# A graph network of three attention layers and one dot-product layer: one row buffer for all layers, another order at each layer's head, four sum buffers in the last GAT layer

## The chip, the cores and the metric

The kernel runs on one core of one Trainium2 chip. The time is the device time of one execution in microseconds. Before the change the median of 3 runs was 5872.57 us (5862.34 to 5873.54).

## What is computed

50,000 nodes with 256 features each pass a layer norm and a relu, three graph attention (GAT) layers and a residual addition, and then a second layer norm and relu, a dot-product attention layer over the graph and a residual addition. The graph of the first part has 75,000 edges: 12,500 drawn pairs in both directions and one loop per node.

```python
def _gat_layer(x, W, al, ar, b, src, dst, apply_act):
    h = (x @ W).reshape(N_NODES, HEADS, HEAD_DIM)
    el = jnp.einsum('nhd,hd->nh', h, al)
    er = jnp.einsum('nhd,hd->nh', h, ar)
    e = jax.nn.leaky_relu(el[src] + er[dst], negative_slope=NEG_SLOPE_ATTN)
    m = jax.ops.segment_max(e, dst, num_segments=N_NODES)
    ex = jnp.exp(e - m[dst])
    s = jax.ops.segment_sum(ex, dst, num_segments=N_NODES)
    a = ex / s[dst]
    out = jax.ops.segment_sum(h[src] * a[:, :, None], dst, num_segments=N_NODES)
    ...   # + b; leaky_relu with slope 0.01 in all but the last layer

# dot-product layer (8 heads of 32):
s = jnp.einsum('edh,edh->eh', q[row], k[col])
m = jax.ops.segment_max(s, row, num_segments=N)
e = jnp.exp(s - m[row])
attn = e / jax.ops.segment_sum(e, row, num_segments=N)[row]
out = jax.ops.segment_sum(attn[:, None, :] * v[col], row, num_segments=N)
return out.reshape(N, -1) @ Wo.T + bo

h = jnp.maximum(_layernorm(x), 0.0);  x = x + _L0_gnn_ref(h, ...)
h = jnp.maximum(_layernorm(x), 0.0);  x = x + _L1_gnn_ref(h, ...)   # the dot layer
```

## The kernel before

The nodes are padded and cut in blocks of 128, and 7 blocks make a batch; there are 56 batches. A block also holds the edges that end at its nodes: up to 128 edges between different nodes beside each node's own loop edge. The edges are sorted once, then the stages run one after another, each as a block of its own with its own buffers: `project("first")` (layer norm, relu, product with the first GAT weights), two of `gat_layer`, `last_gat_layer`, `project("qkv")`, `dot_layer`. All node rows between stages go through tables in device memory.

What a graph layer does for a batch, in the names of the code:

- SyncE loads the batch's own rows (`load_own`) and the walls, which mark where one node's edges end (`load_walls`). GpSimd gathers one row per edge by an indirect DMA, block by block (`gather`).
- VectorE makes a one-hot matrix of edge by node (`OneHot.make`), TensorE turns it (`OneHot.turn`), ScalarE copies it (`OneHot.copy`), and TensorE spreads the target's share of the logit over the edges with it (`spread_er`, in the dot layer `spread_q`).
- `EdgeSoftmax`: VectorE adds up the logits, TensorE turns them (`turn`), VectorE runs two scans for the maximum (`scan_forward` L719, `scan_back`) and lowers by it, ScalarE exponentiates, two more scans give the sums, TensorE turns them back (`turn_back` L757), and VectorE inverts (`invert` L763) and makes the weights.
- For each block: VectorE weighs the gathered rows (`weigh` L1253 in the last layer); TensorE sums them by node in PSUM (`add_up` L1354, L1358, L1360 there: messages, x of the residual, and bias); VectorE weighs the node's own row (`weigh_own` L1261) and adds it to the sum (`average` L1267). In the other layers the average is then turned, activated and multiplied by the next weights on TensorE, and stored.

The order on each engine is written out by hand. `over_batches` calls `first()`, the head, and then `batch(a, after)` for each batch, 52 in a loop and 4 behind it. In `batch`, `ahead(weigh, a, b, 3, after)` runs weigh three blocks ahead of block b, across the border of batches, `ahead(add_up, a, b, 2, after)` the sum two ahead, and the steps of the softmax of the next two batches stand between the blocks at fixed b. Engines meet by counted semaphores. In the last layer `p_sum` has two PSUM buffers, used by blocks in turn:

```python
pe.wait_ge(messages, n + 1)
pe.wait_ge(averaged, n + (AHEAD - 1))
nc.tensor.matmul(p_sum[q][:, 0:ROW], hot.rows[:, a.s, b, :], rows[:, a.s, b, 0, :], ...
```

The gathered rows of a block stand in `rows`, which each layer allocates and clears anew with VectorE, since an edge slot that holds no edge must hold a number: `dve.memset(rows[:], 0.0)` in `first()`, with SyncE's first `load_own` and GpSimd's first `gather` behind it (`rows_clear`). The last layer clears `x_rows` as well (L1271, then `rows`, L1272). In `project`, VectorE clears `xin` (L1558) and SyncE's first loads wait for it (`zeroed`).

## Time and profile before

| | |
|---|---|
| median of 3 runs | 5872.57 us |
| the profiled execution, its own time | 5867.43 us |
| its span | 5865.7 us |
| its mean granted clock of TensorE | 0.965 |
| busy over the span | TensorE 87%, VectorE 82%, ScalarE 35%, GpSimd 29% |

The tables and rows are of one profiled execution, whose span is the time from the first to the last instruction. PE is TensorE, PEld its loading of weights, DVE VectorE, ACT ScalarE, POOL GpSimd, SP SyncE; SPq is the issuing of SyncE's DMAs. In a row of a timeline stand start and duration in us, engine, line, operation, output<-inputs, shapes and count, and in brackets how long the engine was idle before it and who released it. In a row of windows stand the stretch, its length, the busy time and count of PE, PEld, DVE, ACT and POOL, the granted clock (1.00 is 2.4 GHz, 0.50 is 1.2 GHz), the busy share of the DMA engines and GB/s. In a row of waits stand the waiter, the releaser, us in total, times, and the longest. "x3" behind a DMA or matmul counts instructions. Of the stages: the layers of the graph begin with an entry at about 820, 1724, 2627 and 4746 us, the projections at 297 and 3541 us.

### The profile page before, as it was taken

What the parts mean: (1) busy time and instruction counts of PE and PEld (TensorE: products, weight loads), DVE (VectorE), ACT (ScalarE), POOL (GpSimd) and SP (SyncE); (2) the same over time, 40 slices, a digit from 0 to 9 for tenths busy, and PEclk for the clock granted to TensorE, in tenths of its full rate; (3) what the DMA queues carried; (4) which work ended last, traced back from release to release, by engine and by line L of the source; (5) the groups of instructions that cost most, each with busy time, mean ns of one, the idle gap of its engine ahead of it and who ended that gap; (6) DMA issues with size and microseconds to landing.
All of it is one profiled execution on the core that took longest, in us unless ns stands there. A gap on an engine that the chain in (4) does not pass through costs nothing. (4 is left out here: it accounts for less than half of the span.)

```text
span 5865.7 us, 110305 instructions
## 1 busy us (share of the span) xinstructions
PE 5129.1 (87%) x24194; PEld 3596.2 (61%) x24194; DVE 4824.4 (82%) x14485; ACT 2054.5 (35%) x6836; POOL 1684.9 (29%) x1602
## 2 busy tenths in 40 slices
PE   0189979999979999987888887999999959999999
PEld 0056657777757777764555554555555536667766
DVE  7667759999978999986877876777777769999998
ACT  0067745555545555541111102222222212222222
POOL 0100024444424444425454530000000024334442
PEclk9999979999989999998999998999999979999999
DMA  0056645454534545536677764555555447777775
GB/s 18 15 191 210 210 141 158 156 161 156 156 122 138 157 155 162 157 115 192 211 217 221 214 187 151 177 177 177 177 177 177 164 167 253 250 239 256 249 249 183
DMA packets 927974, 1032.28 MB, mean 176 GB/s; under 512 B 77344, under 2 KB 845256, under 8 KB 927824
## 3 DMA queue, kind: packets, MB, share of 16 engines
q1 hardware_dynamic: 839504, 898.82, 47.1%
q0 software_dynamic: 88320, 131.95, 7.5%
q14 instruction: 116, 0.95, 0.0%
q8 instruction: 34, 0.56, 0.0%
HBM read 743.14 MB, written 418.35 MB: 198 GB/s over the span
## 5 line engine op out<-in xcount | busy, mean ns | idle before, releaser
L855 POOL DMA_INDIRECT gat_rows<-table,gat_place x784 | 811.0, 1034 | 1501.4 <-DVE gat_place L900 659.2
L1652 PE MATMUL qkv_product<-w_qkv,qkv_hidden_t 128*128 128x256 f32 (+1 forms) x3136 | 1081.6, 488 | 0.0
L1722 POOL DMA_INDIRECT dot_rows<-kv_table,dot_place x392 | 424.5, 1083 | 1891.9 <-issue 1382.2
L1051 PE MATMUL gat_p_next<-kept_w_gat,gat_mean_t 128*128 128x280 f32 x3136 | 881.8, 404 | 0.0
L1652 PEld LDWEIGHTS qkv_product<-w_qkv,qkv_hidden_t 128*128 128x128 f32 x3136 | 566.7, 191 | 231.7 <-issue 188.3
L1051 PEld LDWEIGHTS gat_p_next<-kept_w_gat,gat_mean_t 128*128 128x128 f32 x3136 | 578.3, 191 | 150.7 <-DVE gat_mean_t L944 41.0
L1542 DVE TENSOR_TENSOR qkv_rows<-qkv_product,b_qkv_row 128x256 f32<-128x256 f32 (+1 forms) x784 | 399.9, 552 | 275.2 <-PE qkv_product L1652 272.6
L1180 POOL DMA_INDIRECT gat_rows<-table,gat_place x392 | 425.3, 1085 | 484.9 <-DVE gat_x_rows L1267 314.4
L1033 PE MATMUL gat_p_sum<-gat_rows,gat_onehot 128*128 128x264 f32 x1568 | 505.0, 404 | 20.5 <-DVE gat_rows L921 3.6
L1105 ACT ACTIVATE gat_mean_t<-gat_p_mean,kept_b_col 128x128 f32<-128x128 f32 x1568 | 494.4, 372 | 47.5 <-PE gat_p_mean L1042 41.0
L1114 ACT COPY gat_out_rows<-gat_p_next 128x264 f32<-128x264 f32 x784 | 296.5, 378 | 608.4 <-PE gat_p_next L1051 608.4
L1652 PE MATMUL first_product<-kept_w_gat,first_hidden_t 128*128 128x280 f32 x1568 | 441.5, 404 | 0.0
L1953 PE MATMUL dot_p_next<-kept_w_o,dot_mean_t 128*128 128x256 f32 x1568 | 412.9, 387 | 13.4 <-DVE dot_x_rows L1841 13.3
L1354 PE MATMUL gat_p_sum<-gat_rows,gat_onehot 128*128 128x264 f32 x784 | 294.9, 460 | 98.8 <-DVE gat_x_rows L1267 87.2
L937 DVE TENSOR_TENSOR gat_mean<-gat_p_sum,gat_rows 128x256 f32<-128x256 f32 x784 | 330.7, 422 | 28.9
L944 DVE SCALAR_TENSOR_TENSOR gat_mean_t<-gat_mean_t 128x256 f32<-128x256 f32 x784 | 326.3, 416 | 23.5 <-ACT gat_mean_t L1105 8.6
L808 ACT COPY gat_onehot_t<-gat_p_turn 128x512 f32<-128x512 f32 x336 | 178.9, 533 | 463.0 <-PE gat_p_turn L801 463.0
L1953 PEld LDWEIGHTS dot_p_next<-kept_w_o,dot_mean_t 128*128 128x128 f32 x1568 | 290.4, 193 | 79.0 <-issue 27.4
L929 DVE SCALAR_TENSOR_TENSOR gat_rows<-gat_p_sum,gat_rows 128x256 f32<-128x256 f32 x784 | 320.8, 409 | 2.0 <-PE gat_p_sum L1033 2.0
L921 DVE TENSOR_TENSOR gat_rows<-gat_rows,gat_weight 128x256 f32<-128x256 f32 x784 | 317.1, 405 | 0.2 <-issue 0.2
L1042 PE MATMUL gat_p_mean<-kept_ident,gat_mean 128*128 128x128 f32 x1568 | 310.5, 280 | 1.6 <-ACT gat_mean_t L1105 1.6
L1642 PEld LDWEIGHTS qkv_turned<-kept_ident,qkv_hidden 128*128 128x128 f32 x784 | 106.3, 142 | 312.6 <-issue 270.1
(260 smaller groups left out, 9719.4 us busy)
## 6 DMA issues: line engine op xcount, KB each, us to landing
gat_rows<-table SPq DMA_DIRECT2D x168, 896.0 KB, 5.3
table<-gat_out_rows SPq DMA_DIRECT2D x112, 924.0 KB, 4.3
kv_table<-qkv_rows SPq DMA_DIRECT2D x56, 1792.0 KB, 9.4
table<-first_rows SPq DMA_DIRECT2D x56, 924.0 KB, 4.2
q_table<-qkv_rows SPq DMA_DIRECT2D x56, 924.0 KB, 4.3
dot_q_rows<-q_table SPq DMA_DIRECT2D x56, 924.0 KB
x<-gat_x_rows SPq DMA_DIRECT2D x56, 896.0 KB, 5.0
dot_rows<-kv_table SPq DMA_DIRECT2D x56, 896.0 KB, 9.6
```

Source lines behind the costliest of these rows:

```text
L855: pool.indirect_dma_start(rows[:, a.s, b, 0, :], None, table_in, bass.IndirectOffsetOnAxis(place[:, a.s, b:b + 1], 0), bounds_check=N - 1, ...
L929: dve.scalar_tensor_tensor(out=v, in0=p_sum[q][:, F:ROW].unsqueeze(2).to_broadcast([P, HEADS, HD]), scalar=1.0, in1=v, op0=ALU.add, op1=AL ...
L937: dve.tensor_tensor(mean[:, q], p_sum[q][:, 0:F], rows[:, a.s, b, 1, 0:F], ALU.add).then_inc(averaged, 1)
L944: dve.scalar_tensor_tensor(out=v, in0=v, scalar=SLOPE_ACT, in1=v, op0=ALU.mult, op1=ALU.max).then_inc(activated, 1)
L1033: nc.tensor.matmul(p_sum[q][:, 0:ROW], hot.rows[:, a.s, b, :], rows[:, a.s, b, 0, :], start=True, stop=True).then_inc(summed, 1)
L1051: last = nc.tensor.matmul(p_next[q][:, 0:WCOLS], mean_t[:, ring(a, b), c, :], k.w_gat[:, layer + 1, c, :], start=(c == 0), stop=(c == 1))
L1105: last = nc.scalar.activation(mean_t[:, ring(a, b), c, :], p_mean[:, c * P:(c + 1) * P], ACT.Identity, bias=k.b_col[:, layer, c:c + 1])
L1180: pool.indirect_dma_start(rows[:, a.s, b, 0, :], None, table_in, bass.IndirectOffsetOnAxis(place[:, a.s, b:b + 1], 0), bounds_check=N - 1, ...
L1542: last = dve.tensor_tensor(rows[m][:, a.q, b, 0:cols], product[m][r][:, 0:cols], bias, ALU.add)
L1652: last = nc.tensor.matmul(product[m][out][:, 0:cols], hidden_t[:, r, c, :], w[:, c, :], start=(c == 0), stop=(c == 1))
L1722: pool.indirect_dma_start(rows[:, a.s, b, 0:KV], None, kv_table, bass.IndirectOffsetOnAxis(place[:, a.s, b:b + 1], 0), bounds_check=N - 1, ...
L1953: nc.tensor.matmul(p_next[:, 0:F], mean_t[:, ring(a, b), c, :], k.w_o[:, c, :], start=(c == 0), stop=False)
```

## The change

It does four things.

1. `k.rows` is one tile of 14784 numbers a partition, allocated behind the sorting. GpSimd clears it once, in the block of the first projection. `gat_layer`, `last_gat_layer` and `dot_layer` take their `rows` as views of it. The memsets of `rows`, of `x_rows` and of `xin` are gone, and with them the waits of SyncE, GpSimd and VectorE for `rows_clear` and `zeroed`. In the dot layer the nodes' own V rows get a tile of their own (`own_v`).
2. In the heads of the four graph layers the weighing, sums and averages of batch 0 stand ahead of the softmax of batch 1, on VectorE, TensorE and ScalarE.
3. The last GAT layer has four sum buffers (`SUMS`), which blocks use in turn; TensorE's wait for a free buffer looks four blocks back, not two.
4. There the sum is issued three blocks ahead, not two, and weigh four, not three; `weigh_own` and `average` stay as they are.

```diff
-        rows = s.sb("rows", [P, RG, BATCH, 2, ROW])
+        rows = k.rows[:].rearrange("p (s b j c) -> p s b j c", s=RG, b=BATCH, j=2)
...
-                dve.memset(rows[:], 0.0).then_inc(rows_clear, 1)
-                dve.wait_ge(rows_clear, 1)
                 dve.sem_inc(averaged, AHEAD)
...
                         shares(a)
-                a = Batch(0, 0)
-                for b in range(4):
-                    weigh(a, b)
-                for b in range(3):
-                    weigh_own(a, b)
-                    average(a, b)
-                leak(a, 0)
+                        for b in range(4):
+                            weigh(a, b)
+                        for b in range(3):
+                            weigh_own(a, b)
+                            average(a, b)
+                        leak(a, 0)
...
-                    a = Batch(0, h)
-                    for g in range(2):
-                        hot.turn(pe, a, g)
-                        spread_er(a, g)
-                    soft.turn(pe, a)
-                    if h == 0:
-                        soft.turn_back(pe, a)
-                a = Batch(0, 0)
+                a, then = Batch(0, 0), Batch(0, 1)
+                for g in range(2):
+                    hot.turn(pe, a, g)
+                    spread_er(a, g)
+                for g in range(2):
+                    hot.turn(pe, then, g)
+                soft.turn(pe, a)
+                for g in range(2):
+                    spread_er(then, g)
+                soft.turn_back(pe, a)
                 for b in range(3):
                     add_up(a, b)
                 for b in range(2):
                     turn_mean(a, b)
+                soft.turn(pe, then)
...
 
+SUMS = 4
...
+        p_sum = [s.ps(f"p_sum{i}", [P, 512]) for i in range(SUMS)]
...
-                dve.memset(x_rows[:], 0.0)
-                dve.memset(rows[:], 0.0).then_inc(rows_clear, 1)
-                dve.wait_ge(rows_clear, 1)
                 dve.sem_inc(averaged, AHEAD)
...
-                a = Batch(0, 0)
-                for b in range(3):
-                    weigh(a, b)
-                weigh_own(a, 0)
-                average(a, 0)
+                        for b in range(4):
+                            weigh(a, b)
+                        weigh_own(a, 0)
+                        average(a, 0)
...
-                    ahead(weigh, a, b, 3, after)
+                    ahead(weigh, a, b, 4, after)
...
-                pe.wait_ge(averaged, n + (AHEAD - 1))
-                nc.tensor.matmul(p_sum[q][:, 0:ROW], hot.rows[:, a.s, b, :], rows[:, a.s, b, 0, :],
+                pe.wait_ge(averaged, n + (AHEAD + 1 - SUMS))
+                nc.tensor.matmul(sums(a, b)[:, 0:ROW], hot.rows[:, a.s, b, :], rows[:, a.s, b, 0, :],
...
             def first():
-                for h in range(2):
-                    a = Batch(0, h)
-                    for g in range(2):
-                        hot.turn(pe, a, g)
-                        spread_er(a, g)
-                    soft.turn(pe, a)
-                    if h == 0:
-                        soft.turn_back(pe, a)
-                a = Batch(0, 0)
-                for b in range(2):
+                a, then = Batch(0, 0), Batch(0, 1)
+                for g in range(2):
+                    hot.turn(pe, a, g)
+                    spread_er(a, g)
+                for g in range(2):
+                    hot.turn(pe, then, g)
+                soft.turn(pe, a)
+                for g in range(2):
+                    spread_er(then, g)
+                soft.turn_back(pe, a)
+                for b in range(3):
                     add_up(a, b)
+                soft.turn(pe, then)
...
-                    ahead(add_up, a, b, 2, after)
+                    ahead(add_up, a, b, 3, after)
...
         @block.sync
         def _(sp):
-            sp.wait_ge(zeroed, 1)
...
             def first():
 
-                dve.memset(xin[:], 0.0).then_inc(zeroed, 1)
...
+        if er is not None:
+            @block.gpsimd
+            def _(pool):
+                pool.memset(k.rows[:], 0.0).then_inc(cleared, 1)
+                pool.wait_ge(cleared, 1)
...
-        rows = s.sb("rows", [P, RG, BATCH, 3 * F])
+        rows = k.rows[:, 0:RG * BATCH * KV].rearrange("p (s b c) -> p s b c", s=RG, b=BATCH)
...
             def load_own(a):
-                sp.dma_start(rows[:, a.s, :, KV:3 * F],
...
-                for h in range(3):
-                    a = Batch(0, h)
-                    for g in range(2):
-                        hot.turn(pe, a, g)
-                    for b in range(BATCH if h < 2 else 5):
-                        spread_q(a, b)
-                    if h < 2:
-                        soft.turn(pe, a)
-                    if h == 0:
-                        soft.turn_back(pe, a)
-                a = Batch(0, 0)
+                a, then, last = (Batch(0, h) for h in range(3))
+                for g in range(2):
+                    hot.turn(pe, a, g)
+                for b in range(BATCH):
+                    spread_q(a, b)
+                for g in range(2):
+                    hot.turn(pe, then, g)
+                for b in range(2):
+                    spread_q(then, b)
+                soft.turn(pe, a)
+                soft.turn_back(pe, a)
                 for b in range(3):
                     add_up(a, b)
                 for b in range(2):
                     turn_mean(a, b)
+                for b in range(2, BATCH):
+                    spread_q(then, b)
+                soft.turn(pe, then)
+                for g in range(2):
+                    hot.turn(pe, last, g)
+                for b in range(5):
+                    spread_q(last, b)
...
         sort_edges(nc, k, src, dst, (by_dst, by_src))
+        k.rows = s.sb("rows", [P, RG * BATCH * 2 * ROW])
```

The new order of TensorE at the head of the last GAT layer. There `gat2_p_turn` are the turned one-hots, `gat2_p_er` the spread logits, `gat2_p_soft` the softmax's turns (from `trio`: forward, from `powers`: back) and `gat2_p_sum0` the first sum buffer. Before:

```order
L801 MATMUL gat2_p_turn<-kept_ident,gat2_onehot 128x128 x4
L1344 MATMUL gat2_p_er<-kept_er,gat2_onehot_t 128x16 x4
L801 MATMUL gat2_p_turn<-kept_ident,gat2_onehot 128x128 x3
L1344 MATMUL gat2_p_er<-kept_er,gat2_onehot_t 128x16 x3
L713 MATMUL gat2_p_soft<-kept_ident,gat2_trio 56x128 x3
L757 MATMUL gat2_p_soft<-kept_ident,gat2_powers 128x56 x3
L801 MATMUL gat2_p_turn<-kept_ident,gat2_onehot 128x128 x4
L1344 MATMUL gat2_p_er<-kept_er,gat2_onehot_t 128x16 x4
L801 MATMUL gat2_p_turn<-kept_ident,gat2_onehot 128x128 x3
L1344 MATMUL gat2_p_er<-kept_er,gat2_onehot_t 128x16 x3
L713 MATMUL gat2_p_soft<-kept_ident,gat2_trio 56x128 x3
L1354 MATMUL gat2_p_sum0<-gat2_rows,gat2_onehot 128x264
```

After:

```order
L801 MATMUL gat2_p_turn<-kept_ident,gat2_onehot 128x128 x4
L1343 MATMUL gat2_p_er<-kept_er,gat2_onehot_t 128x16 x4
L801 MATMUL gat2_p_turn<-kept_ident,gat2_onehot 128x128 x3
L1343 MATMUL gat2_p_er<-kept_er,gat2_onehot_t 128x16 x3
L801 MATMUL gat2_p_turn<-kept_ident,gat2_onehot 128x128 x7
L713 MATMUL gat2_p_soft<-kept_ident,gat2_trio 56x128 x3
L1343 MATMUL gat2_p_er<-kept_er,gat2_onehot_t 128x16 x7
L757 MATMUL gat2_p_soft<-kept_ident,gat2_powers 128x56 x3
L1353 MATMUL gat2_p_sum0<-kept_rows,gat2_onehot 128x264
L1357 MATMUL gat2_p_sum0<-gat2_x_rows,kept_ident 128x256
L1359 MATMUL gat2_p_sum0<-kept_b2_parts,kept_ones_b 128x256
L1353 MATMUL gat2_p_sum1<-kept_rows,gat2_onehot 128x264
```

The second batch's one-hots are turned ahead of the first batch's logits, and the sums of batch 0 come ahead of the second batch's turn of logits, not behind it.

The end of that head and the entry of the loop, on TensorE as well; the branch rows are the loop's entry. Before:

```order
L1354 MATMUL gat2_p_sum1<-gat2_rows,gat2_onehot 128x264
L1358 MATMUL gat2_p_sum1<-gat2_x_rows,kept_ident 128x256
L1360 MATMUL gat2_p_sum1<-kept_b2_parts,kept_ones_b 128x256
L653 UNCONDITIONAL_BRANCH
L653 ISA
L1353 REGISTER_ALU
L1354 MATMUL gat2_p_sum0<-gat2_rows,gat2_onehot 128x264
L1358 MATMUL gat2_p_sum0<-gat2_x_rows,kept_ident 128x256
```

After:

```order
L1353 MATMUL gat2_p_sum2<-kept_rows,gat2_onehot 128x264
L1357 MATMUL gat2_p_sum2<-gat2_x_rows,kept_ident 128x256
L1359 MATMUL gat2_p_sum2<-kept_b2_parts,kept_ones_b 128x256
L713 MATMUL gat2_p_soft<-kept_ident,gat2_trio 56x128 x3
L653 UNCONDITIONAL_BRANCH
L653 ISA
L1352 REGISTER_ALU
L1353 MATMUL gat2_p_sum3<-kept_rows,gat2_onehot 128x264
```

The head now fills three buffers, and the loop starts with the fourth, where it started again with the first.

TensorE in the head of the dot layer, where `dot_p_q` are the spread q rows and `dot_p_mean` the turned averages. Before:

```order
L801 MATMUL dot_p_turn<-kept_ident,dot_onehot 128x128 x7
L1928 MATMUL dot_p_q<-dot_q_rows,dot_onehot_t 128x264 x7
L713 MATMUL dot_p_soft<-kept_ident,dot_trio 56x128 x3
L757 MATMUL dot_p_soft<-kept_ident,dot_powers 128x56 x3
L801 MATMUL dot_p_turn<-kept_ident,dot_onehot 128x128 x7
L1928 MATMUL dot_p_q<-dot_q_rows,dot_onehot_t 128x264 x7
L713 MATMUL dot_p_soft<-kept_ident,dot_trio 56x128 x3
L801 MATMUL dot_p_turn<-kept_ident,dot_onehot 128x128 x7
L1928 MATMUL dot_p_q<-dot_q_rows,dot_onehot_t 128x264 x5
L1936 MATMUL dot_p_sum<-dot_rows,dot_onehot 128x264 x3
L1944 MATMUL dot_p_mean<-kept_ident,dot_mean 128x128 x4
```

After:

```order
L801 MATMUL dot_p_turn<-kept_ident,dot_onehot 128x128 x7
L1930 MATMUL dot_p_q<-dot_q_rows,dot_onehot_t 128x264 x7
L801 MATMUL dot_p_turn<-kept_ident,dot_onehot 128x128 x7
L1930 MATMUL dot_p_q<-dot_q_rows,dot_onehot_t 128x264 x2
L713 MATMUL dot_p_soft<-kept_ident,dot_trio 56x128 x3
L757 MATMUL dot_p_soft<-kept_ident,dot_powers 128x56 x3
L1938 MATMUL dot_p_sum<-kept_rows,dot_onehot 128x264 x3
L1946 MATMUL dot_p_mean<-kept_ident,dot_mean 128x128 x4
L1930 MATMUL dot_p_q<-dot_q_rows,dot_onehot_t 128x264 x5
L713 MATMUL dot_p_soft<-kept_ident,dot_trio 56x128 x3
L801 MATMUL dot_p_turn<-kept_ident,dot_onehot 128x128 x7
```

The second batch's seven turns and two of its spreads now stand ahead of the first batch's turn of logits (L713), and the sums and turned averages of batch 0 stand ahead of the rest of the second batch.

## Rows read from the trace of the kernel before

**Rows 1.** Windows of the last and the second GAT layer's loops (columns above).

```profile
2688.10:3462.50 774.40, 683.71 (x3170) 437.97 (x3169) 618.66 (x1887) 86.00 (x204) 389.64 (x358) 0.96 0.70 214
...
1000.00:1050.00 50.00, 49.53 (x279) 39.62 (x279) 47.28 (x148) 28.08 (x104) 24.47 (x24) 1.00 0.47 148
```

**Rows 2.** Waits in the last GAT layer's loop, 2760 to 3480 us.

```profile
DVE gat_inverse L763 <- PE gat_p_soft L757: 91.5, 47, 2.1
...
PE gat_p_sum L1354 <- DVE gat_x_rows L1267: 75.5, 183, 0.8
```

**Rows 3.** One line of the source, L763, in the last GAT layer.

```profile
L763 DVE RECIPROCAL gat_inverse<-gat_p_soft x51: 507/508/509, 2692.7 to 3451.4; 128x56 f32<-128x56 f32 x51
```

**Rows 4.** Timeline of a clean batch, last GAT layer.

```profile
2995.29 0.51 DVE L763 RECIPROCAL gat_inverse<-gat_p_soft 128x56 f32<-128x56 f32 x1 [1.94 <-PE gat_p_soft L757]
...
3001.43 0.41 DVE L719 TENSOR_TENSOR_SCAN gat_run_max<-gat_walls,gat_p_soft 56x128 f32<-56x128 f32 x1
...
3003.51 0.41 DVE L1253 TENSOR_TENSOR gat_rows<-gat_rows,gat_weight 128x256 f32<-128x256 f32 x1
...
3006.85 0.30 PEld L1354 LDWEIGHTS gat_p_sum<-gat_rows,gat_onehot 128*128 128x128 f32 x2 [0.38 <-DVE gat_x_rows L1267]
...
3008.13 0.97 PEld L1344 LDWEIGHTS gat_p_er<-kept_er,gat_onehot_t 128*128 128x128 f32 x8
...
3008.94 0.40 PEld L801 LDWEIGHTS gat_p_turn<-kept_ident,gat_onehot 128*128 128x128 f32 x3
...
3009.50 0.26 PEld L757 LDWEIGHTS gat_p_soft<-kept_ident,gat_powers 56*128 56x128 f32 x3 [0.17 <-issue]
...
3009.93 0.51 DVE L763 RECIPROCAL gat_inverse<-gat_p_soft 128x56 f32<-128x56 f32 x1 [1.95 <-PE gat_p_soft L757]
...
3016.07 0.41 DVE L719 TENSOR_TENSOR_SCAN gat_run_max<-gat_walls,gat_p_soft 56x128 f32<-56x128 f32 x1
```

**Rows 5.** Windows of that layer: one stretch at low clock, one clean batch.

```profile
2894.00:2897.00 3.00, 3.00 (x9) 1.77 (x9) 1.64 (x4) 0.00 (x0) 2.23 (x2) 0.50 0.19 51
...
2999.52:3014.17 14.65, 12.91 (x63) 8.26 (x63) 12.10 (x38) 1.68 (x4) 7.64 (x7) 1.00 0.73 220
```

**Rows 6.** Timeline of the first projection's entry.

```profile
297.76 1.28 ACT L1589 ACT_TABLE_LOAD   x1 [297.76 <-PEq L68]
...
305.31 0.40 SPq L607 DMA_DIRECT2D first_xin<-in_x  x1
```

**Rows 7.** Timeline of the first GAT layer's head.

```profile
820.00 3.42 SPq L690 DMA_DIRECT2D gat_walls<-walls  x4
...
835.33 1.01 SPq L868 DMA_DIRECT2D gat_rows<-table  x2
...
863.33 0.21 DVE L905 TENSOR_TENSOR gat_logit<-gat_rows,gat_p_er 128x56 f32<-128x56 f32 x1 [5.54 <-ACT gat_logit L1096]
```

**Rows 8.** Timeline of the last GAT layer's head.

```profile
2627.52 3.24 SPq L690 DMA_DIRECT2D gat_walls<-walls  x4
...
2638.16 12.38 DVE L1272 MEMSET gat_rows<- 128x14784 f32 x1 [3.03 <-issue]
...
2650.56 1.61 SPq L1193 DMA_DIRECT2D gat_rows<-table  x3
...
2678.84 0.21 DVE L1237 TENSOR_TENSOR gat_logit<-gat_rows,gat_p_er 128x56 f32<-128x56 f32 x1 [5.54 <-ACT gat_logit L1397]
```

**Rows 9.** Timeline of the dot layer's head.

```profile
4746.93 3.31 SPq L690 DMA_DIRECT2D dot_walls<-walls  x4
...
4768.45 1.00 SPq L1735 DMA_DIRECT2D dot_rows<-kv_table  x2
...
4792.47 0.49 PE L713 MATMUL dot_p_soft<-kept_ident,dot_trio 128*56 128x128 f32 x3 [1.70 <-DVE dot_trio L706]
...
4796.66 1.11 PE L801 MATMUL dot_p_turn<-kept_ident,dot_onehot 128*128 128x128 f32 x4
...
4800.53 0.42 DVE L1804 TENSOR_TENSOR dot_rows<-dot_rows,dot_p_q 128x256 f32<-128x256 f32 x1 [2.62 <-ACT dot_own_logit L2001]
```

120 lines of the change are left out of this document (64 added, 56 removed).

## The prediction

> **What bounds the kernel now.** I read the windows of a loop of each kind first, then the waits of the last GAT layer's loop, then one of its batches on the timeline, and last the heads of the layers. In the loop of the second GAT layer TensorE is busy for 49.53 of 50 us, with VectorE at 47.28 [rows 1]; the change alters nothing inside that loop, nor in the first layer's, the dot layer's or the two projections'. In the last GAT layer's loop no engine is full: of 774.40 us TensorE is busy for 683.71 and VectorE for 618.66, and DMA stands at 0.70 [rows 1]. The reader is to see two waits there that form a ring [rows 2]: TensorE waits at L1354 for the averages of L1267, which free one of two sum buffers (183 times in 47 batches, 75.5 us), and VectorE waits at L763 for TensorE's L757 in each batch (91.5 us in 47 batches, 1.9 each). The heads are another kind of place: there DMAs are held back by a clearing of buffers, and every engine then waits for them.
>
> **The loop of the last GAT layer, before.** L763 runs once a batch. Between its first and last of 51 starts lie 3451.4 − 2692.7 = 758.7 us, so a batch takes 758.7 / 50 = 15.17 us on average [rows 3]. A clean batch takes 3009.93 − 2995.29 = 14.64 us [rows 4]. The difference, 0.53 us a batch, is the clock: in some stretches TensorE's granted clock is 0.50, which is its level of 1.2 GHz, and in the clean batch 1.00, which is 2.4 GHz [rows 5]; TensorE waited often in both. In the clean batch TensorE is busy for 12.91 us and VectorE for 12.10 [rows 5], so 14.64 is set by the ring. It reads so [rows 4]: an add_up at 3006.85 had waited 0.38 us for an average; 1.28 us later TensorE starts the eight spreads of er (3008.13), at 3008.94 three turns, at 3009.50 the turn back, and at 3009.93 VectorE may invert, after 1.95 us of idling.
>
> **Four sum buffers.** Nothing is added to either engine: the same instructions run, add_up is issued three blocks ahead in place of two and weigh four in place of three. With four buffers an add_up waits for an average four blocks back, which is long done when it comes up. What it still needs is weigh of its own block, and its place in TensorE's order. I follow the ring that is left, in durations of the clean batch [rows 4]:
> - inverse to the next running maximum, VectorE's row of work: 3016.07 − 3009.93 = 6.14 us;
> - running maximum to the weigh that the third add_up from there needs: 3003.51 − 3001.43 = 2.08, and 0.41 for itself, 2.49 together;
> - on TensorE that add_up, 3008.13 − 3006.85 = 1.28, the three turns of the next one-hots, 3009.50 − 3008.94 = 0.56, and one more add_up, 1.28;
> - the spread of er, the other turns and the turn back up to the inverse: 3009.93 − 3008.13 = 1.80.
>
> The sum is 6.14 + 2.49 + 1.28 + 0.56 + 1.28 + 1.80 = 13.55, say 13.6 us, where there were 14.64: 1.04 less. What is late next is VectorE's own row with a short wait, and TensorE's 12.91 right behind it. The 0.53 of clock dips is the unknown. They stand in stretches where TensorE is held up, and there will be fewer of these; but it still idles 0.7 us a batch. If they stay, the batch takes 14.13 and 53 batches give 1.04 × 53 = 55 us; if they go, 13.6 and (15.17 − 13.6) × 53 = 83. I take 13.8, nearer to the end without dips as the clean batches are most: (15.17 − 13.8) × 53 = 73 us. The ends of this term are 0, if a wait for something else takes the place of the one removed, and (15.17 − 12.91) × 53 = 120, if only TensorE's work is left.
> The Trainium skill, "TensorE: Matmul & The Clock Gate", section "A second HAM failure mode: psum-queue depth-cycling", tells of a kernel in which cycling through PSUM banks made the engine idle briefly between groups of matmuls, and the clock swing between its two levels. Here both appear together, with clock 0.50 in one window and 1.00 in another [rows 5] and two buffers in turn. By that rule deeper buffers remove the swings, and the saving would be the 83 us, the total 10 us lower.
>
> **The clearing in the heads.** VectorE loses its memsets (its own time there hides nothing else), and the DMAs that waited for them are issued right behind the walls.
> - Both projections: the first load waits for L1558 and starts at 305.31. Without it, it can start when the block is entered, about where ScalarE's table load stands, 297.76 [rows 6]: 7.5 us each, 15 together. The second is the same code on another source, and its memset the same tile; I price it alike. The lower end is the memset's duration itself, some 6.0 each.
> - GAT layers 0 and 1: the own loads are issued at 835.33, and will be behind the walls, which end at 820.00 + 3.42 = 823.42: 11.9 us earlier [rows 7]. Does the rest move with them? The first add of logits comes at 863.33, 28.00 after the own loads; in the last GAT layer it comes at 2678.84, 28.28 after its 2650.56 [rows 7, 8]. With clearings of different length ahead of them the two agree to 0.3 us, so the head hangs on this start. 2 × 11.9 = 23.8.
> - Last GAT layer: 2650.56 − (2627.52 + 3.24) = 19.8 us [rows 8].
> - Dot layer: 4768.45 − (4746.93 + 3.31) = 18.2 us [rows 9]; the q rows are asked for just before the walls and will then share the DMA engines with these loads, so I take 16 (ends 12 and 18).
>
> Together 15 + 23.8 + 19.8 + 16 = 74.6.
> New is a memset of the same 14784 elements a partition on GpSimd, beside the first projection, where GpSimd has no other work and 500 us pass before a gather. VectorE needed 12.38 us for that size [rows 8]; even five times that would be hidden. It costs nothing unless it holds up VectorE at the projection's start, up to 6 us, the time by which it would outlast the first loads (12.4 from entry, against about 6). The Trainium skill, "SBUF — State Buffer", section "Who interferes with whom", says that a VectorE instruction in a two-port mode and a GpSimd one shut each other out for their whole length, which a tensor_scalar there could meet; no row of before has the two together. By that rule the first projection gives about 2 of its 7.5, and the total is 6 us higher.
> The separate tile for the dot layer's own V rows, and the waits dropped on all three queues, change no duration: same sizes, same engines.
>
> **The head's order.** VectorE idles 5.54 us for the first spreads of er of the second batch, in GAT 0 as in the last layer [rows 7, 8], waiting for ScalarE's copy of them. The change sets batch 0's weighing, sums and averages ahead of the second softmax, so this work fills the gap, and the first sums no longer stand behind the second softmax. I take the gap and a little for TensorE's earlier entry: 6 each in GAT 0 and 1 (ends 4 and 7.3), 12. In the last layer three add_ups, not two, come ahead of the second batch's turn, and if TensorE stands at 1.2 GHz there, each takes twice 1.28, 2.6 us; I take 4.5 (2 to 8). In the dot layer a wait of 2.62 us at L1804 (4800.53) goes [rows 9]. Against that, batch 0's turn at 4792.47, which had waited only 1.70 for VectorE, now comes behind the second batch's one-hot turns and two products, which took from 4796.66 to about 4800.53, 3.9 us [rows 9]. So that one is worth nothing, between −2 and +2.6. Sum 16.5.
>
> **The sum.** 73 + 74.6 + 16.5 = 164. The profiled execution took 5867.43 us, its span 5865.7, 2 us less; 5867.4 − 164 = 5703. The median of the three runs, 5872.57, is 5 us above the profiled one, and the middle of the changed kernel's runs is to be compared with it; with these 5 and 2 for rounding, my forecast is 5710 us.
>
> **Rivals.**
> 1. *The buffers give nothing.* The ring closes over another link, for instance weigh in VectorE's order, and the loop keeps 15.17. For it: VectorE's row from inverse to inverse holds 12.10 us of work with small dependency waits among it, and DMA at 0.70 may be late now and then. Against it: TensorE's waits at L1354 name the averages. Then only the heads remain, 91 us: 5782 in the median of runs.
> 2. *TensorE alone is left and stays at 2.4 GHz.* The loop takes 12.91 a batch; 120 + 91 = 211 us: 5661. Against it is that VectorE's 12.10 must fit beside it without a wait, which the sum above doesn't give.
> 3. *The heads give half.* In the last layer's head VectorE waited 3.03 us with "issue" between the memsets of L1271 and L1272 [rows 8]: it had nothing to execute. The memsets may have covered such starting costs on all engines, which then stand bare, and DMAs issued earlier meet the stores of the stage before. Against it are the 28.00 and 28.28 us. Then 45 of the 91 are lost: 5755.
> 4. *Slower.* In the last layer the first add_ups run at half clock and TensorE, which leaves the head at 1.2 GHz, doesn't come up in the loop, as work is now handed to it evenly with a short wait in each block. Its work of 12.91 would take 25.8, 10.7 more than 15.17 per batch. It decides from 164 / (25.8 − 13.8) = 14 batches spent so, of 53; at all 53 the time would be about 6340. Against it: the clean batch had waits as well, and its clock was 1.00.
> 5. *The change doesn't do what it says*, as when the add_ups still wait for averages because VectorE's weigh_own stays one block ahead: that is the first rival's time.
>
> **Chances.** The forecast, anything from 5680 to 5745, 0.62; rival 1 with 5, 0.10; rival 2, 0.10; rival 3, 0.15; rival 4, 0.03. The range of 8 in 10 runs from 5668, between the forecast's lower end and rival 2, to 5768, half-way from rival 3 to rival 1, and leaves out rival 1, rival 4 and half of rival 2. A change of 0.2%, 12 us, is what a measurement here can tell. All cases but rival 4 are faster by more: 0.96 faster, 0.01 the same, 0.03 slower.
>
> **What would show it.** In the changed trace: starts of L763's successor in the last layer 13.6 to 14.1 us apart, its wait for the turn back below 1 us (before 1.95), no wait of TensorE for averages; own loads right behind the walls in each head; GpSimd's memset near 300, done by 315, with VectorE not idle beyond the loads; the 5.54 gap gone. The forecast is wrong if that period is over 14.6 or under 13.2, or if the first add of logits comes more than 30 us behind the own loads.

## The result, and where the time went

The changed kernel takes 5671.11 us in the median of 4 runs (5665.28 to 5672.51), the one before 5873.06 us in the median of 4 (5862.34 to 5876.12): 0.9657 of it, 95% interval 0.9641 to 0.9674, 202 us less. The forecast was 5710 with a range of 5668 to 5768: the time lies in the range, 3 us above its lower end, and outside the 5680 to 5745 to which the forecast alone had given 0.62. By the time alone, rival 2 with its 5661 is nearer; only the trace tells the two apart. The profiled execution took 5672.27 us, its span 5670.2, which is 195.5 less than the span before. Here is where these 195.5 us lie. A stage is counted from its entry to the next one's: for a graph layer the entry is the first load of walls, for a projection ScalarE's table load, and the last stage ends with the span.

| stage | before | after | saved | forecast |
|---|---|---|---|---|
| first projection | 522.2 | 515.8 | 6.4 | 7.5 |
| GAT layer 0 | 903.5 | 881.4 | 22.1 | 17.9 |
| GAT layer 1 | 904.0 | 880.8 | 23.2 | 17.9 |
| last GAT layer | 914.6 | 802.5 | 112.2 | 97.3 |
| second projection | 1204.8 | 1197.3 | 7.5 | 7.5 |
| dot layer | 1118.8 | 1094.6 | 24.2 | 16 |
| sum | | | 195.6 | 164 |

The row of the dot layer is the least sure. Its loop, which the change leaves alone, took 991.0 us from the third inverse to the last before and 992.3 after, but between 984.2 and 996.3 in the profiled executions of the other kernels below; from its entry to the third inverse it took 96.8 us before and 71.3 after.

**The loop of the last GAT layer.** The row of L763 in the source view of the kernel after, which answers to [rows 3]:

```profile
L763 DVE RECIPROCAL gat_inverse<-gat_p_soft x50: 506/507/508, 2642.6 to 3311.8; 128x56 f32<-128x56 f32 x50
```

50 inverses from 2642.6 to 3311.8 are 669.2 / 49 = 13.66 us a batch, where there were 15.17. The waits of the same loop, after (waiter <- releaser: us in total, times, longest), which answer to [rows 2]:

```profile
PE gat_p_sum L1353 <- DVE kept_rows L1256: 66.5, 99, 0.9
...
DVE gat_inverse L763 <- PE gat_p_soft L757: 47.1, 50, 2.4
```

TensorE waits for averages no more; what is left is a wait for weighed rows, 99 times, two a batch. (The row of its weight loads still names the average as releaser, 50 times. But for the sum that starts at 3004.33 in the batch below, the last average had ended at 3003.56, and the weighing of its rows at 3004.20.) VectorE's wait at the inverse has fallen from 1.9 to 0.9 us. A clean batch of the kernel after on the timeline, which answers to [rows 4]:

```profile
2997.38 0.51 DVE L763 RECIPROCAL gat_inverse<-gat_p_soft 128x56 f32<-128x56 f32 x1 [0.57 <-PE gat_p_soft L757]
...
3003.48 0.40 DVE L719 TENSOR_TENSOR_SCAN gat_run_max<-gat_walls,gat_p_soft 56x128 f32<-56x128 f32 x1
...
3005.56 0.41 DVE L1256 TENSOR_TENSOR kept_rows<-kept_rows,gat_weight 128x256 f32<-128x256 f32 x1
...
3006.09 0.71 PE L1353 MATMUL gat_p_sum<-kept_rows,gat_onehot 128*128 128x264 f32 x2 [0.41 <-DVE kept_rows L1256]
...
3007.37 0.66 PE L801 MATMUL gat_p_turn<-kept_ident,gat_onehot 128*128 128x128 f32 x4
...
3007.87 0.61 PE L1353 MATMUL gat_p_sum<-kept_rows,gat_onehot 128*128 128x264 f32 x2
...
3009.05 1.06 PE L1343 MATMUL gat_p_er<-kept_er,gat_onehot_t 128*128 x8
...
3010.42 0.39 PE L757 MATMUL gat_p_soft<-kept_ident,gat_powers 56*128 56x56 f32 x3
...
3010.85 0.51 DVE L763 RECIPROCAL gat_inverse<-gat_p_soft 128x56 f32<-128x56 f32 x1 [0.81 <-PE gat_p_soft L757]
```

The reader can add up the ring here: from the inverse to the running maximum 6.10 (3003.48 − 2997.38); from there to the weighing at 3005.56 2.08, and 0.41 for itself; 0.12 until TensorE's sum starts at 3006.09, which had waited 0.41 us for it; 1.28 for that sum, 0.50 for the turns, 1.18 for one more sum (3009.05 − 3007.87); 1.80 to the next inverse. That is 13.47, and it must be, since each link starts where the last one ends. What shows a closed ring is that both its hand-overs are waited for: TensorE's sum for the weighing (0.41 us), VectorE's inverse for TensorE (0.81 us). The forecast had 13.55 with the same links, each within 0.12 us.

Not all batches are clean. Four windows of the kernel after (stretch, length, busy time and count of PE, PEld, DVE, ACT, POOL, then granted clock, DMA share, GB/s): the loop; 1.5 us shortly ahead of a fall of the clock; the same 1.5 us of the batch before, which no fall followed; 1.5 us behind the fall:

```profile
2650.00:3280.00 630.00, 568.00 (x2864) 381.09 (x2863) 557.83 (x1711) 78.08 (x185) 354.99 (x324) 0.99 0.79 241
...
2729.43:2730.93 1.50, 0.59 (x3) 0.53 (x4) 1.47 (x6) 0.00 (x0) 1.17 (x2) 1.00 0.23 62
...
2715.93:2717.43 1.50, 0.57 (x4) 0.49 (x4) 1.47 (x5) 0.00 (x0) 1.17 (x2) 1.00 0.25 68
...
2732.43:2733.93 1.50, 1.50 (x4) 0.76 (x3) 1.47 (x5) 0.00 (x0) 0.76 (x1) 0.50 0.92 320
```

TensorE was busy for 0.59 of 1.5 us ahead of the fall, at clock 1.00, and then ran at 0.50, 1.2 GHz. But one batch earlier it was busy for 0.57 us in the same place, and the clock stayed at 1.00: such a stretch, of 0.57 or 0.58 us, stands in every batch of this loop, and what sets off the fall in one of them these rows don't show. A batch with a fall takes 15.02 to 15.04 us. Between 2642.6 and 3311.8 six of 49 batches are of this kind, where before 18 of 54 took 16.0 us or more. The mean clock of the loop is 0.99; of [rows 1] it was 0.96.

**The heads.** The timeline of the kernel after in the first GAT layer's head, with the first add of logits (or first product with q) of the last GAT and the dot layer behind the dots, answers to [rows 7 to 9]:

```profile
813.60 0.39 DVE L897 COPY gat_place<-kept_index 128x7 int32<-128x7 int32 x4 [9.73 <-PEq L68]
...
813.69 3.50 SPq L690 DMA_DIRECT2D gat_walls<-walls  x4
...
814.79 1.07 POOL L853 DMA_INDIRECT kept_rows<-table,gat_place  x1 [504.56 <-DVE gat_place L897]
...
817.23 4.96 SPq L866 DMA_DIRECT2D kept_rows<-table  x4
...
829.05 0.21 DVE L902 TENSOR_TENSOR gat_logit<-kept_rows,gat_p_er 128x56 f32<-128x56 f32 x1 [12.07 <-DMA kept_rows<-table,gat_place]
...
2591.90 0.21 DVE L1240 TENSOR_TENSOR gat_logit<-kept_rows,gat_p_er 128x56 f32<-128x56 f32 x1 [12.50 <-DMA kept_rows<-table,gat_place]
...
4590.72 0.42 DVE L1809 TENSOR_TENSOR kept_rows<-kept_rows,dot_p_q 128x256 f32<-128x256 f32 x1 [11.52 <-DMA kept_rows<-kv_table,dot_place]
```

And rows of the kernel before that did not stand ahead of the prediction, the first places and the first gather of layer 0 and the same three first uses of gathered rows:

```profile
835.45 0.32 DVE L900 COPY gat_place<-kept_index 128x7 int32<-128x7 int32 x3
...
836.64 1.33 POOL L855 DMA_INDIRECT gat_rows<-table,gat_place  x1 [582.02 <-DVE gat_place L900]
...
850.80 0.21 DVE L905 TENSOR_TENSOR gat_logit<-gat_rows,gat_p_er 128x56 f32<-128x56 f32 x1 [11.69 <-DMA gat_rows<-table,gat_place]
...
2666.31 0.21 DVE L1237 TENSOR_TENSOR gat_logit<-gat_rows,gat_p_er 128x56 f32<-128x56 f32 x1 [12.25 <-DMA gat_rows<-table,gat_place]
...
4785.08 0.42 DVE L1804 TENSOR_TENSOR dot_rows<-dot_rows,dot_p_q 128x256 f32<-128x256 f32 x1 [12.03 <-DMA dot_rows<-kv_table,dot_place]
```

Counted from the entry, the first use of gathered rows comes at 15.36 us (829.05 − 813.69), where it came at 30.80; in the last layer at 16.01 (2591.90 − 2575.89), from 38.79; in the dot layer at 15.09 (4590.72 − 4575.63), from 38.15. In every row it waits for the gather, whose DMA reads the places (`gat_place`, `dot_place`), not for own loads. The gather itself starts 1.10 us after the entry, from 16.64. It is released by the places, which VectorE makes: in the kernel before they stood behind VectorE's own memset (835.45), now they are made at the entry (813.60).

**The first projection.** Its entry on the timeline of the kernel after answers to [rows 6]:

```profile
297.81 0.40 SPq L607 DMA_DIRECT2D first_xin<-in_x  x1
...
297.81 12.42 POOL L1638 MEMSET kept_rows<- 128x14784 f32 x1 [43.07 <-POOLq L68]
...
305.95 4.30 DVE L1526 TENSOR_SCALAR first_rstd<-first_mv 128x7 f32<-128x7 f32 x1
...
310.28 0.21 ACT L1590 ACTIVATE first_rstd<-first_rstd 128x7 f32<-128x7 f32 x1 [11.12 <-DVE first_rstd L1526]
```

The loads start 7.5 us sooner. But the tensor_scalar of L1526, 0.17 us in the kernel before, takes 4.30 and ends at 310.25; GpSimd's memset ends at 297.81 + 12.42 = 310.23. ScalarE waits for the tensor_scalar. So the stage saves 6.4 us, 1.1 less than the loads.

### The profile page after: what moved, and what is told of

The parts are those of the page before. It is cut to its first block and busy times, and to the rows that moved or that the text cites. A ratio compares the mean times of both kernels' runs of the same rounds, so it can differ in the third digit from the quotient of the medians.

```text
span 5670.2 us, 110294 instructions
## 1 busy us (share of the span) xinstructions
PE 5069.1 (89%) x24194; PEld 3575.3 (63%) x24194; DVE 4747.4 (84%) x14478; ACT 2058.8 (36%) x6836; POOL 1701.6 (30%) x1603
## 5 line engine op out<-in xcount | busy, mean ns | idle before, releaser
L853 POOL DMA_INDIRECT kept_rows<-table,gat_place x784 | 812.4, 1036 | 1393.1 <-DVE gat_mean L934 643.6
L1728 POOL DMA_INDIRECT kept_rows<-kv_table,dot_place x392 | 424.4, 1083 | 1852.3 <-DVE dot_place L1800 1254.3
L1184 POOL DMA_INDIRECT kept_rows<-table,gat_place x392 | 428.3, 1093 | 377.7 <-DVE gat_x_rows L1270 180.1
L1027 PE MATMUL gat_p_sum<-kept_rows,gat_onehot 128*128 128x264 f32 x1568 | 504.5, 404 | 20.6 <-DVE kept_rows L918 3.1
L934 DVE TENSOR_TENSOR gat_mean<-gat_p_sum,kept_rows 128x256 f32<-128x256 f32 x784 | 330.6, 422 | 28.9
L941 DVE SCALAR_TENSOR_TENSOR gat_mean_t<-gat_mean_t 128x256 f32<-128x256 f32 x784 | 325.1, 415 | 19.4 <-ACT gat_mean_t L1101 4.0
L1353 PE MATMUL gat_p_sum<-kept_rows,gat_onehot 128*128 128x264 f32 x784 | 273.2, 431 | 73.8 <-DVE kept_rows L1256 73.6
L926 DVE SCALAR_TENSOR_TENSOR kept_rows<-gat_p_sum,kept_rows 128x256 f32<-128x256 f32 x784 | 321.0, 409 | 2.0 <-PE gat_p_sum L1027 2.0
L918 DVE TENSOR_TENSOR kept_rows<-kept_rows,gat_weight 128x256 f32<-128x256 f32 x784 | 318.3, 407 | 0.0
```

The source lines that it names most:

```text
L853: pool.indirect_dma_start(rows[:, a.s, b, 0, :], None, table_in, bass.IndirectOffsetOnAxis(place[:, a.s, b:b + 1], 0), bounds_check=N - 1, ...
L926: dve.scalar_tensor_tensor(out=v, in0=p_sum[q][:, F:ROW].unsqueeze(2).to_broadcast([P, HEADS, HD]), scalar=1.0, in1=v, op0=ALU.add, op1=AL ...
L934: dve.tensor_tensor(mean[:, q], p_sum[q][:, 0:F], rows[:, a.s, b, 1, 0:F], ALU.add).then_inc(averaged, 1)
L941: dve.scalar_tensor_tensor(out=v, in0=v, scalar=SLOPE_ACT, in1=v, op0=ALU.mult, op1=ALU.max).then_inc(activated, 1)
L1184: pool.indirect_dma_start(rows[:, a.s, b, 0, :], None, table_in, bass.IndirectOffsetOnAxis(place[:, a.s, b:b + 1], 0), bounds_check=N - 1, ...
L1728: pool.indirect_dma_start(rows[:, a.s, b, 0:KV], None, kv_table, bass.IndirectOffsetOnAxis(place[:, a.s, b:b + 1], 0), bounds_check=N - 1, ...
```

## Experiments

Two theories stood after the comparison. The *ring theory*: four buffers turn the ring of the averages into one through the weighing, 13.47 us long, and this gives 83 us whatever the rest does; the heads hang on the gathers, and everything else of the gain is there. The rival: the heads gave what was forecast, with the own loads as their cause, and the loop the rest.

**Two sum buffers in the changed kernel.**

```diff
-SUMS = 4
+SUMS = 2
...
-                    ahead(weigh, a, b, 4, after)
+                    ahead(weigh, a, b, 3, after)
...
-                    ahead(add_up, a, b, 3, after)
+                    ahead(add_up, a, b, 2, after)
```

(The head of the last layer weighs three blocks and sums two, accordingly.)

> The changed kernel with the last GAT layer's loop put back: two sum buffers, sums two blocks ahead, weighing three ahead. Ring theory: the loop's period returns from 13.66 to 15.2 us on average (clean batches 14.64), 53 x 1.57 = 83 us are lost, 5671 becomes about 5754, and what is left of the gain, 118 us, is the heads and the projections. Rival (the heads gave only the 91 us that were forecast, and the buffers the rest): 5782, with first inverses in the heads no earlier than the 11.9 us of the own loads.

Measured: 5758.57 us (5752.16 to 5763.43), ratio to the kernel before 0.981 (0.9793 to 0.9828). Its waits in the loop are those of [rows 2] again:

```profile
PE gat_p_sum L1353 <- DVE gat_x_rows L1270: 78.2, 187, 0.8
...
DVE gat_inverse L763 <- PE gat_p_soft L757: 95.3, 49, 2.1
```

So 110 us of the gain stay without the buffers. Forecast for the heads and projections were 91, and the rival's 5782 is not reached. From the third inverse to the last the loop takes 806.9 us, where the changed kernel takes 721.0.

**Four sum buffers in the kernel before.**

```diff
-        p_sum = [s.ps(f"p_sum{i}", [P, 512]) for i in range(2)]
+        p_sum = [s.ps(f"p_sum{i}", [P, 512]) for i in range(4)]
...
-                pe.wait_ge(averaged, n + (AHEAD - 1))
+                pe.wait_ge(averaged, n + (AHEAD + 1 - 4))
...
-                    ahead(add_up, a, b, 2, after)
+                    ahead(add_up, a, b, 3, after)
```

(And weigh four ahead; the buffer's number goes by block modulo four, and the head weighs four blocks and sums three.)

> The kernel before with only the last GAT layer's loop changed: four sum buffers, sums three ahead, weighing four ahead; clearing and head order as before. Ring theory: period 13.46 clean, a gain of about 83 us, 5873 becomes about 5790; its sum with the gain of the two-buffer kernel is the whole 202. Rival (the loop profits from the earlier head or from the row buffer too): under 60 us gained, or a period above 14.

Measured: 5786.59 us (5781.28 to 5787.72), ratio 0.9857 (0.984 to 0.9873), 82 us less than the 5868.76 us that the kernel before took beside it. The loop's waits are the new ones without any of the other changes:

```profile
PE gat_p_sum L1354 <- DVE gat_rows L1253: 64.2, 96, 0.9
...
DVE gat_inverse L763 <- PE gat_p_soft L757: 46.4, 49, 2.4
```

82 and 110 make 192, near the whole: beside the same 5868.76 the changed kernel's 5671.11 is 198 less. So the two parts are independent but for a rest of 6 us, which is no more than the spread of the runs. In this kernel's trace the loop takes 722.5 us from the third inverse to the last, 1.5 more than in the changed kernel.

**Four buffers with the old depth.** Is it the buffers, or that sums and weighing are issued further ahead?

```diff
-                    ahead(weigh, a, b, 4, after)
+                    ahead(weigh, a, b, 3, after)
...
-                    ahead(add_up, a, b, 3, after)
+                    ahead(add_up, a, b, 2, after)
```

(The head of the last layer weighs three blocks and sums two, accordingly; `SUMS` stays at 4.)

> The changed kernel with four sum buffers, but in the last GAT layer's loop sums only two blocks ahead and weighing three, as before. Buffer theory: the same ring of 13.47 us is left, since the turn back stands behind a sum whose weighing is at the same place of VectorE's row; 5671 within 10 us. Rival (the depth of the lookahead gives part of it): a period between 13.8 and 14.6, up to 60 us slower.

Measured: 5670.08 us (5663.86 to 5676.05), ratio 0.966 (0.9644 to 0.9676), the same as the changed kernel. L763 in seven clean batches on end, source view:

```profile
L763 DVE RECIPROCAL gat_inverse<-gat_p_soft x7: 506/508/508, 2856.6 to 2937.4; 128x56 f32<-128x56 f32 x7
```

(2937.4 − 2856.6) / 6 = 13.47 us, and from the third inverse to the last it is 721.0 us, as in the changed kernel. The buffers give the whole gain of the loop; the greater depth gives nothing.

**One-hots made at another block.** If the ring is right, it names its next link to shorten: VectorE's row from the inverse to the weighing holds the making of one-hots, 1.08 us, which nobody there waits for.

```diff
-                    if b == 4 and after >= 3:
+                    if b == 1 and after >= 3:
                         hot.make(dve, a.plus(3))
```

> The changed kernel with one step of VectorE moved in the last GAT layer's loop: the one-hots of the third batch ahead are made at block 1 of a batch, where VectorE idles 0.6 to 0.9 us for the turn back, and not at block 4, between the inverse and the weighing that TensorE waits for. Ring theory: the ring of 13.47 us loses that step's 1.08 us and gets back about 0.3 at the inverse, so the period comes to 12.7 by the ring and to about 13.0 by TensorE's work, 0.5 us less a batch, 25 us in all: about 5645. Rival (VectorE's whole row bounds the loop, wherever a step stands): 13.47 again, 5671; or slower, if the inverse is late by the full 1.08.

Measured: 5624.75 us (5617.17 to 5629.98), ratio 0.9582 (0.9566 to 0.9598), 46 us less than the changed kernel. Source view of L763 over 17 inverses, waits and window of its loop:

```profile
L763 DVE RECIPROCAL gat_inverse<-gat_p_soft x17: 494/507/508, 2805.8 to 3008.6; 128x56 f32<-128x56 f32 x17
```

```profile
PE gat_p_sum L1353 <- DVE kept_rows L1256: 21.7, 53, 0.4
...
DVE gat_inverse L763 <- PE gat_p_soft L757: 0.8, 1, 0.8
```

```profile
2650.00:3280.00 630.00, 605.95 (x3091) 405.67 (x3090) 596.47 (x1840) 84.01 (x199) 354.40 (x344) 1.00 0.85 260
```

(3008.6 − 2805.8) / 16 = 12.68 us a batch, against 12.7 by the ring. The wait at the inverse has gone, and TensorE is busy for 605.95 of 630 us with the clock at 1.00 throughout. With that wait gone the ring is not the only limit: VectorE's own row without it is 13.47 − 0.81 = 12.66 us, the same figure, and this run can't tell the two apart. From the third inverse to the last the layer takes 670.2 us, 50.8 less than the changed kernel; the spans of the two profiled executions differ by 55.2 and the medians by 46.

The expectation was 25 us, since it took TensorE's 12.91 us of [rows 5] as a floor of 13.0. That floor was false: 605.95 us in 630 / 12.68 = 49.7 batches are 12.2 us a batch. A clean batch of the changed kernel shows the same, with as many matmuls as the window of [rows 5]:

```profile
2997.38:3010.85 13.47, 12.13 (x63) 8.15 (x64) 12.05 (x38) 1.70 (x5) 7.93 (x8) 1.00 0.80 246
```

63 matmuls count 12.13 us of busy time here and 12.91 in the clean batch of before, where TensorE stood idle six times and not twice. So a busy time taken where an engine is often held up is more than its work.

**The head order of before, in all four layers.** The edit puts the old `first()` of TensorE, VectorE and ScalarE back, as in the diff above read backwards; the last layer's head still fills three buffers.

> The changed kernel with the head order of before in all four graph layers; row buffer and four sums stay. Order theory: each GAT layer's second inverse comes 6.9, 6.9 and about 4 us later after its entry, the dot layer's 2.6, and the stages end so much later: about +19 us, 5690. Rival (with the clearing gone the order no longer matters, or matters only in the head and is made up in the loop): +0 to +5 us.

Measured: 5690.12 us (5687.34 to 5694.43), ratio 0.9693 (0.9677 to 0.971), 19 us more than the changed kernel. Counted from the entry, the second inverse comes at 42.3, 44.0, 42.8 and 55.7 us in the four layers, where the changed kernel has it at 37.1, 36.5, 38.2 and 53.6: 5.1, 7.5, 4.7 and 2.1 us, 19.4 together. The single figures are less sure than their sum: in the other kernels with the new order the same inverse comes at 35.9 to 37.5, 36.2 to 37.1, 36.0 to 39.2 and 53.3 to 54.6 us. All of them lie below the old order's. What the head loses is not made up later.

**The head order of before, in the dot layer alone.**

> The changed kernel with the head order of before in the dot layer alone. Head theory: its second inverse comes 2.2 us later after the entry of the layer, and the stage ends 0 to 2.5 us later: 5671 to 5674. Rival of the forecast (the new order is worth nothing or costs up to 2 us there, as the sums stand behind two more products): 5669 to 5671.

Measured: 5674.57 us (5671.02 to 5677.19), ratio 0.9664 (0.9648 to 0.968). Time alone cannot tell 2 us apart here. The trace can: the second inverse comes at 4633.45 − 4577.86 = 55.59 us after the entry, and at 53.55 in the changed kernel. So the new order is worth 2.0 us to the dot layer's head, with 1.0 to 2.3 by the spread above, and the forecast had allowed up to 2.6.

**Own rows loaded ahead of walls.**

```diff
             def first():
-                for h in range(RG):
-                    soft.load_walls(sp, Batch(0, h))
                 for h in range(RG):
                     load_own(Batch(0, h))
+                for h in range(RG):
+                    soft.load_walls(sp, Batch(0, h))
```

> The changed kernel with SyncE's first loads in the other order in the four graph layers: own rows ahead of walls, so own rows start 3.3 to 3.4 us sooner. Theory A, on which the forecast of the heads stood (the head hangs on the start of the own loads): each first inverse 3.3 us sooner, 13 us in all, 5658. Theory B (it hangs on the gathers, which stand in GpSimd's queue and wait only for their places): first inverses within 0.5 us of the changed kernel's, no gain in all (5671), or a small loss, where the walls come too late for the first scan.

Measured: 5676.35 us (5669.22 to 5681.33), ratio 0.9667 (0.965 to 0.9683), no gain. Layer 0's head on the timeline:

```profile
814.98 5.24 SPq L866 DMA_DIRECT2D kept_rows<-table  x4
...
816.07 1.07 POOL L853 DMA_INDIRECT kept_rows<-table,gat_place  x1 [505.07 <-DVE gat_place L897]
...
830.22 0.21 DVE L902 TENSOR_TENSOR gat_logit<-kept_rows,gat_p_er 128x56 f32<-128x56 f32 x1 [11.96 <-DMA kept_rows<-table,gat_place]
...
832.71 0.41 DVE L719 TENSOR_TENSOR_SCAN gat_run_max<-gat_walls,gat_p_soft 56x128 f32<-56x128 f32 x1 [1.39 <-DMA gat_walls<-walls]
```

The own loads stand first now, at the entry, yet the first add of logits comes 830.22 − 814.98 = 15.24 us after it, against 15.36, and the walls are late for the first scan by 1.39 us. The first inverse comes at 21.4, 21.3 and 21.6 us in the three GAT layers, where the changed kernel has it at 21.3, 21.4 and 21.9. So the head doesn't hang on the own loads (theory A). That it hangs on the gathers (theory B) is not tested by a run that moves them alone; it rests on the releaser in the rows, and on the shifts: from before to after the gather came 15.5 us sooner in GAT layer 0, 23.0 in the last and 22.8 in the dot layer, the first use 15.4, 22.8 and 23.1.

**The clearing put off.**

```diff
+                pool.wait_ge(scaled, 2)
                 pool.memset(k.rows[:], 0.0).then_inc(cleared, 1)
```

> The changed kernel with GpSimd's clearing of the row buffer put off until the first projection has scaled its second batch. Shared-port theory: the first tensor_scalar of the projection takes 0.2 us, not 4.30, it hands on about 4 us sooner, of which 1.2 reach the end of the stage (7.5 earlier loads against 6.3 earlier next stage), so the entry of the first layer comes at 812.5, not 813.7; a later tensor_scalar is stretched up to 12 us, hidden or not. Rival (the 4.30 us are VectorE's wait for the statistics, whatever GpSimd does): the same instruction takes over 4 us again, nothing is gained.

Measured: 5676.83 us (5668.13 to 5680.39), ratio 0.9672 (0.9658 to 0.9687), which is not clear of the changed kernel. Timeline:

```profile
306.33 0.17 DVE L1526 TENSOR_SCALAR first_rstd<-first_mv 128x7 f32<-128x7 f32 x1
...
313.48 12.42 POOL L1639 MEMSET kept_rows<- 128x14784 f32 x1 [58.47 <-DVE first_shift L1533]
...
321.94 3.99 DVE L1526 TENSOR_SCALAR first_rstd<-first_mv 128x7 f32<-128x7 f32 x1
```

The first tensor_scalar is short again, and the one that meets the memset takes 3.99 us: 321.94 + 3.99 = 325.93, and the memset ends at 313.48 + 12.42 = 325.90. VectorE's instruction is held until GpSimd's ends, to 0.03 us, in both places. Not all of VectorE's work is: in this trace its copies out of PSUM and its batch statistics ran beside the memset in 0.42 us each, as they do without it. But the gain failed to come: from first load to first walls the projection takes 519.1 us, where the changed kernel takes 515.9 (813.69 − 297.81). Inside the loop the hold is dearer than at its start.

**The clearing in 28 pieces.**

```diff
-                pool.memset(k.rows[:], 0.0).then_inc(cleared, 1)
+                for i in range(28):
+                    pool.memset(k.rows[:, i * 528:(i + 1) * 528], 0.0).then_inc(cleared, 1)
```

> The changed kernel with GpSimd's one clearing of 14784 numbers a partition cut into 28 of 528, one behind another. Shared-port theory: a tensor_scalar then waits at most for the piece that is running, about 0.45 us, if it gets in between two pieces; the first one takes under 0.7 us in place of 4.30, the first layer is entered about 1.2 us sooner after the projection's first load (514.7 us, as before the change, and not 515.9), 1 us in 5671. Rival (the pieces follow so closely that VectorE doesn't get in): 4 us again.

Measured: 5671.93 us (5670.55 to 5672.31), ratio 0.9667 (0.9654 to 0.968). Timeline:

```profile
297.75 13.53 POOL L1639 MEMSET kept_rows<- 128x528 f32 x28 [43.05 <-POOLq L68]
...
305.86 0.61 DVE L1526 TENSOR_SCALAR first_rstd<-first_mv 128x7 f32<-128x7 f32 x1
```

The tensor_scalar gets in between two pieces, in 0.61 us. The stage takes 811.4 − 297.7 = 513.7 us from first load to walls, 2.2 less than in the changed kernel (the expectation was 1.2); in the time of the whole kernel this can't be seen.

**Both together: a version that beats both kernels.**

> The changed kernel with the one-hots made at block 1 in the last GAT layer's loop and the clearing in 28 pieces. Theory: the two gains add, 5671 - 46 - 1 = 5624, period 12.66 us in that loop. Rival (the 46 us were partly a lucky phase of TensorE's clock, which was 1.00 through that loop): some batches at 1.5 us more, 5630 to 5640.

Measured: 5616.45 us (5613.14 to 5620.73), ratio 0.9571 (0.9558 to 0.9584): 251 us below the 5867.60 of the kernel before beside it. The loop's clock is 1.00 over 630 us in this run as well, and from the third inverse to the last that layer takes 669.9 us, so its gain was no luck of one execution. Whether 5616 against 5625 is the pieces or the difference between two sets of runs is left open; both medians' own runs spread over 8 to 13 us.

## The prediction, step by step

1. **What bounds the kernel: right.** The first two GAT layers' loops, the projections' and the dot layer's didn't change: from the third inverse to the last, GAT layer 0 took 803.5 us before (1698.18 − 894.64) and 803.9 after (1669.89 − 866.04).
2. **Four buffers, the ring: right in its links, 13.55 against 13.47.** The mean in the loop was put at 13.8 and is 13.66. (One reading of its lines was off: the 0.38 us ahead of the sum at 3006.85 is idle time of the weight loads; TensorE itself had stood idle for less than 0.2, and the sum doesn't use it.) Between the third inverse and the last the layer saves 804.3 − 721.0 = 83 us against 73 forecast. The term was undersized by 10 us, 0.20 a batch: over these 53 batches the mean went from 804.3 / 53 = 15.18 to 721.0 / 53 = 13.60, against 13.8 forecast. Of that, 0.08 are the ring's, 0.06 the clock's (0.25 us of falls a batch forecast, 13.66 − 13.47 = 0.19 measured), and the other 0.06 come from the last three batches, of which the final one took only 11.58. The Trainium skill, "TensorE: Matmul & The Clock Gate", section "A second HAM failure mode: psum-queue depth-cycling", tells of an engine that idles briefly between groups of matmuls and a clock that swings with it, and the trace agrees in that. That deeper buffers would end the swings was my step from it, and it failed: with four buffers the falls became a third as frequent, but stayed (clock 0.50 in the window above). They went only when the one-hots were moved, which touches no buffer and takes TensorE's wait for weighed rows from 66.5 to 21.7 us. In a clean batch TensorE stands idle for 1.74 us in all before, 1.34 after and 0.49 with the one-hots moved; the falls are 18 of 54, six of 49 and none. So they go with its idling, whatever it waits for; that the idling is their cause is not shown.
3. **The lower bound of the loop, 12.91 by TensorE's work: wrong.** A batch of 12.68 us was run. The step took the busy time of a window in which the engine was held up for its work.
4. **The clearing in the heads of the graph layers: the cause misplaced, the term too small.** The step "the head hangs on this start", the own loads', failed. Its evidence, 28.00 and 28.28 us, was right as a number, but it was measured to the add of logits of the second batch, not to the first one as the text says (that comes at 850.80 in GAT layer 0). And the gathers start about 1.3 us behind the own loads in both layers, both held back by the same memset, so it could not tell the two apart. That VectorE's own time there "hides nothing else" was wrong as well: its memset stood ahead of the places, which the gathers need. The gathers don't queue behind the walls, as the own loads do. Forecast were 23.8 + 19.8 + 16 = 59.6; from entry to first use of gathered rows the four layers save 15.4, 15.3, 22.8 and 23.1, 76.6 together. Of the 17 us between, 3.0 to 3.5 belong to each GAT layer, about the walls' 3.2 to 3.4, and 7 to the dot layer, of which 2.2 had been taken off for the sharing of the DMA engines.
5. **The clearing in the projections: 15 forecast, 13.9 measured.** That the memset on GpSimd "costs nothing unless it holds up VectorE" stood with up to 6 us as a price; it held VectorE up for 4.30, of which 1.1 reached the end. The Trainium skill, "SBUF — State Buffer", section "Who interferes with whom", says that of a VectorE instruction in a two-port mode and a GpSimd one the later is blocked for the whole length of the first. The trace agrees, with VectorE as the one that waits. My price for it, 6 us, was too high: VectorE's seven statistics of the next batch were done when the hold ended, so part of the time was not lost.
6. **The head's order: 16.5 forecast, 19 to 22 measured** (19 by the run with the old order, 21.6 by second inverses less first uses). The wait of 5.54 us at the second batch's logits is gone, as forecast: in GAT layer 0 their add now comes at 841.57 without idling before it. GAT layer 1 gave 8, the dot layer 2 where I had put nothing.
7. **The rivals.** None came. The first (buffers give nothing) falls by the run with four buffers in the kernel before, the second (TensorE alone is left, 5661 us) by the 13.47 us of a clean batch, against its 12.91, though the time came within 10 us of it; the third (heads give half) by the stage table, the fourth (a clock that stays low) by the loop's 0.99, and the fifth (sums still wait for averages) by the waits.
8. **The sum.** Of the 31.5 us by which the forecast fell short of the spans' 195.5, 17 are step 4, 10 step 2, 5 step 6, less 1 of step 5. The other 7 of the 39 between 5710 and 5671 are what I had added for the median and for rounding; here the profiled execution of the changed kernel lies 1 us above its median, where that of the kernel before lay 5.6 below.

## What to carry to other kernels

Where no engine is full, write the loop down as a ring of waits, and price a new buffer by walking the ring that it leaves, link by link on one clean iteration; that ring also names the next edit, here one step of VectorE moved to where it idles, for 46 us more. When several engines are released by the same event, a fixed distance from it to a later step doesn't say which of them the step hangs on: look for the releaser in its own row, and count from its queue. A long clearing that is moved to an idle engine can hold up a busy one; in pieces, here, it held VectorE for 0.61 us and not 4.30, though the time of the whole kernel didn't show it.
